# Two banks of attention maxima taken in one VectorE instruction, with a chain step behind it

## The edit

The two banks become one tile `ps2`. PE raises one semaphore, after the fourth matmul. DVE takes both banks with one TENSOR_REDUCE of 1024 columns (two banks, two heads each) and does the chain step behind it. Everything that waited for two semaphores waits for one.

```diff
-        ps = [pb(f"ps{i}", [128, 512]) for i in range(2)]
+        ps2 = pb("ps2", [128, 2, 512])
+        ps = [ps2[:, i, :] for i in range(2)]
...
                 if u:
-                    pe.wait_ge(s("max0_done"), u)
-                    pe.wait_ge(s("max1_done"), u)
+                    pe.wait_ge(s("max_done"), u)
                 for i in range(2):
                     for e in range(2):
                         ins = mm(ps[e][:, L * i:L * i + L], ...
-                        if i == 1:
-                            ins.then_inc(s(f"max{e}_filled"), 1)
+                ins.then_inc(s("max_filled"), 1)
...
-            def maximum(b, n, e):
+            def maximum(b, n):
                 g, lt = divmod(n, LT)
-                dve.wait_ge(s(f"max{e}_filled"), NS * b + n + 1)
+                dve.wait_ge(s("max_filled"), NS * b + n + 1)
                 if b and n % (NS // 2) == 0:
                     dve.wait_ge(s("shift_ready"), 2 * (b - 1) + n // (NS // 2) + 1)
-                nc.vector.tensor_reduce(nm[:, lt, e, 2 * g:2 * g + 2], ps[e][:, :].rearrange("p (h l) -> p h l", h=2),
-                                        AX.X, ALU.max, negate=True).then_inc(s(f"max{e}_done"), 1)
+                nc.vector.tensor_reduce(nm[:, lt, :, 2 * g:2 * g + 2], ps2[:, :, :].rearrange("p e (h l) -> p e h l", h=2),
+                                        AX.X, ALU.max, negate=True).then_inc(s("max_done"), 1)
...
                     if real(t + 1):
-                        maximum(t + 1, n, 0)
+                        maximum(t + 1, n)
                     chain(chain_steps(t, n))
-                    if real(t + 1):
-                        maximum(t + 1, n, 1)
...
             def shift(b, hf):
-                for e in range(2):
-                    pool.wait_ge(s(f"max{e}_done"), NS * b + 4 * hf + 4)
+                pool.wait_ge(s("max_done"), NS * b + 4 * hf + 4)
```

More of the change, by code:

```diff
@@ L189, in cond_seq_program @@
                   6: pst[1][:, 2:4, :].rearrange("p a l -> p (a l)"), 7: m7}
-        up_bank = [pst[0][:, 0:2, :].rearrange("p a l -> p (a l)"), pst[0][:, 2:4, :].rearrange("p a l -> p (a l)"), ps[0][:, :], ps[1][:, :]]
+        up_bank = [pst[0][:, 0:2, :].rearrange("p a l -> p (a l)"), pst[0][:, 2:4, :].rearrange("p a l -> p (a l)"), ps[0], ps[1]]
         st_bank = [pst[0][:, 2 * i:2 * i + 2, :].rearrange("p a l -> p (a l)") for i in range(2)]
@@ L692, in _ @@
             pe.wait_ge(s("exp_done"), NS * B)
-            for i in range(2):
-                pe.wait_ge(s(f"max{i}_done"), NS * B)
+            pe.wait_ge(s("max_done"), NS * B)
             up_projection(0, 0)
@@ L951, in rotated_basis @@
                 dve.sem_inc(s("fq_ready"), 1)
-            def maximum(b, n, e):
+            def maximum(b, n):
                 g, lt = divmod(n, LT)
-                dve.wait_ge(s(f"max{e}_filled"), NS * b + n + 1)
+                dve.wait_ge(s("max_filled"), NS * b + n + 1)
                 if b and n % (NS // 2) == 0:
                     dve.wait_ge(s("shift_ready"), 2 * (b - 1) + n // (NS // 2) + 1)
-                nc.vector.tensor_reduce(nm[:, lt, e, 2 * g:2 * g + 2], ps[e][:, :].rearrange("p (h l) -> p h l", h=2),
-                                        AX.X, ALU.max, negate=True).then_inc(s(f"max{e}_done"), 1)
+                nc.vector.tensor_reduce(nm[:, lt, :, 2 * g:2 * g + 2], ps2[:, :, :].rearrange("p e (h l) -> p e h l", h=2),
+                                        AX.X, ALU.max, negate=True).then_inc(s("max_done"), 1)
             def shift(b, hf):
-                for e in range(2):
-                    dve.wait_ge(s(f"max{e}_done"), NS * b + 4 * hf + 4)
+                dve.wait_ge(s("max_done"), NS * b + 4 * hf + 4)
                 if b:
```

## The computation

```python
h = _modulate(_layernorm(x), shift_msa, scale_msa)
q, k, v = split(h @ W_qkv + b_qkv)                 # 16 heads of 9
scores = jnp.einsum('blhd,bmhd->bhlm', q * scale, k)
attn = jax.nn.softmax(scores, axis=-1)
x = x + gate_msa * (einsum('bhlm,bmhd->blhd', attn, v) @ W_proj + b_proj)
h = _modulate(_layernorm(x), shift_mlp, scale_mlp)
x = x + gate_mlp * (gelu(h @ W_fc1 + b_fc1) @ W_fc2 + b_fc2)
U, _ = jnp.linalg.qr(P)                            # 144 x 64
R = expm(skew(silu(cond) @ W.T + b))               # one 64 x 64 per batch
z = x @ U
out = x + (z @ R - z) @ U.T
```

## Where the time went without the edit

| what | us |
|---|---|
| median of 3 runs | 371.62 (369.65 to 375.18) |
| the profiled execution | 374.48, its span 372.6 |
| PE busy | 293.7 (79% of the span) |
| DVE busy | 244.6 (66%) |
| ACT busy | 139.5 (37%) |
| POOL busy | 120.9 (32%) |

### One profiled run, no edit

The page is one execution under the profiler, slowest core; times in us unless marked ns, Lnnn a source line. Parts: engine busy times, 40 slices in busy tenths (PEclk is TensorE's granted clock), DMA queues, the critical chain, the costliest instruction groups (busy, mean ns, idle before and its releaser), DMA issues.

```text
span 372.6 us, 7520 instructions
## 1 busy us (share of the span) xinstructions
PE 293.7 (79%) x2613; PEld 175.5 (47%) x2613; DVE 244.6 (66%) x778; ACT 139.5 (37%) x254; POOL 120.9 (32%) x309
## 2 busy tenths in 40 slices
PE   2888966887977868797889787989767988978764
PEld 1333522444434444463545544655445565657553
DVE  6857567667768768859889888863344554544443
ACT  2111112487575545435555455555212141200000
POOL 5812803305208284225262242324555100100000
PEclk9999999999999898979999999999998999956555
DMA  4833321221622312302212100000000000000004
GB/s 117 266 84 106 84 65 24 53 79 43 199 43 55 93 39 51 82 18 60 74 48 58 42 3 4 3 3 2 1 3 0 0 2 1 2 0 0 2 1 127
DMA packets 20285, 17.99 MB, mean 48 GB/s; under 512 B 3541, under 2 KB 18087, under 8 KB 20122
## 3 DMA queue, kind: packets, MB, share of 16 engines
q1 hardware_dynamic: 19638, 16.38, 16.5%
q10 hardware_dynamic: 610, 1.14, 1.0%
HBM read 12.32 MB, written 4.81 MB: 46 GB/s over the span
## 4 chain that ended last, share of the span: by engine, by line
PE 46%; DVE 34%; issue 7%; SPq 4%; ACT 3%; POOL 1%; DMA 0%; DVEq 0%; ACTq 0%; POOLq 0%
DVE nm L959 13%; PE m L666 7%; PE m L495 4%; PE ps L455 4%; PE pst L269 4%; PE m L291 4%; DVE gp L766 4%; PE pst L386 3%; DVE gm L767 2%; PE m L275 2%; PE pst L648 2%; PE pst L270 2%; PE ps L648 2%; SPq L259 2%; PE pst L476 2%
## 5 line engine op out<-in xcount | busy, mean ns | idle before, releaser
L959 DVE TENSOR_REDUCE nm<-ps 128x2 f32<-128x512 f32 x128 | 87.7, 689 | 35.1 <-PE ps L455 31.6
L1197 ACT ACTIVATE pex<-pst 128x1024 f32<-128x1024 f32 x64 | 65.6, 1025 | 39.3 <-PE pst L476 38.3
L455 PE MATMUL ps<-ks,qs 54*128 54x256 bf16 x256 | 28.3, 300 | 28.2 <-DVE nm L959 27.9
L796 DVE TENSOR_SCALAR pm<-m 64x1 f32<-64x1 f32 x64 | 13.6, 213 | 40.6 <-PE m L291 40.0
L495 PE MATMUL m<-pex,ve 128*32 128x256 f32 x512 | 37.4, 413 | 0.0
L1541 POOL TENSOR_TENSOR xin<-xin,res 128x288 f32<-128x288 f32 x16 | 12.7, 792 | 60.6 <-DVE res L989 60.6
L291 PE MATMUL m<-qst,ident 64*64 64x64 f32 (+42 forms) x128 | 20.5, 239 | 15.0 <-DVE qst L802 15.0
L455 PEld LDWEIGHTS ps<-ks,qs 54*128 54x128 bf16 x256 | 10.6, 99 | 42.0 <-issue 36.2
L275 PE MATMUL m<-gm,ident 64*64 64x65 f32 x126 | 24.0, 278 | 7.0 <-DVE gm L767 4.0
L476 PE MATMUL pst<-qs,ks 56*128 56x256 bf16 x256 | 26.5, 286 | 2.8 <-DMA qs<-nmT 1.8
L291 PEld LDWEIGHTS m<-qst,ident 64*64 64x64 f32 x128 | 13.3, 146 | 29.3 <-DVE qst L802 21.5
(11 more groups left out here) (270 smaller groups left out, 574.7 us busy)
## 6 DMA issues: line engine op xcount, KB each, us to landing
scr_qk<-parts SPq DMA_DIRECT2D x24, 144.0 KB, 2.0
qs<-scr_qk SPq DMA_DIRECT2D x96, 36.0 KB
ks<-scr_qk SPq DMA_DIRECT2D x72, 36.0 KB
gates<-scr_ada SPq DMA_DIRECT2D x2, 576.0 KB, 6.0
out_dram<-xin SPq DMA_DIRECT2D x8, 144.0 KB, 2.0
wr<-in_L_cond_W_dram SPq DMA_DIRECT2D x1, 1134.0 KB
xin<-in_x_dram SPq DMA_DIRECT2D x1, 864.0 KB, 5.0
ks<-scr_qk ACTq DMA_DIRECT2D x24, 36.0 KB
```

Of the source, the lines that this page charges most:

```text
L455: ins = mm(ps[e][:, L * i:L * i + L], qs[64 * e:64 * e + KS, b % 3, 2 * g + i, 128 * lt:128 * lt + 128], ks[64 * e:64 * e + KS, b % 3, 2 * ...
L959: nc.vector.tensor_reduce(nm[:, lt, e, 2 * g:2 * g + 2], ps[e][:, :].rearrange("p (h l) -> p h l", h=2), AX.X, ALU.max, negate=True).then_ ...
L1197: nc.scalar.activation(pex[:, n % 4, :, :], pst[0][:, :, :], ACT.Exp, scale=ATT_SCALE).then_inc(s("exp_done"), 1)
```

## Measured

The kernel now needs 3.3% less time.

The changed kernel takes 359.85 us (median of 4 executions, 358.22 to 361.19) against 371.54 (369.65 to 375.18): ratio 0.9672, 95% interval 0.9585 to 0.9759, so 9.0 to 15.4 us less. The forecast was 360.0. The profiled execution took 358.22, its span 356.2.

What follows compares the result with a forecast made beforehand. The bound was taken to be a loop in which PE and DVE wait for each other, with the chain step inside. Gains of 1.8 + 2.5 + 1.4 + 5.1 + 1.3 - 0.4 = 11.7 off 371.62 gave 360.0 us, range 349 to 370.

Steps and rivals of the forecast that it cites:

- The take: DVE's maxima from PSUM: one take of 1024 columns lasts 1.23, saving 0.15 busy time and 0.07 of occupation a step.
- third rival: DVE's take over two banks costs more than two takes; at 1.65 the kernel is slower by 2%, 379; chance 0.09.
- The release: PE may fill again 1.38 after the take's start, with the chain step (0.74) no longer ahead of it.
- semaphores: One wait and one increment fewer per step on PE and DVE: between 0 and 0.15, taken as 0.
- The head start: DVE now waits for the fourth matmul instead of beginning with bank 0: costs 0.1 a step where DVE is otherwise idle.
- The wait that comes: PE's chain matmul waits up to 0.4 for the previous chain step; 5 to 10 us in all, pieces under 0.5.
- The sum: Gains by turn add to 11.7 us, with each step as long as its busier engine; turn 4 at 22.4.
- turns -1 and 0: PE is slower with little attention work, so the loop sets most steps: gain 5.1 of 11.5 idle.
- Turn 2: SP's queue of row shifts and small rows sets its end, so it still ends at about 24: gain 0.
- The -0.4 for a slower PE: In turn 2, a loss of 0.4 if PE slows down after the longer stop.
- First rival: All of PE's 27.9 wait for the maxima goes and nothing else is late: 343.7; chance 0.10.
- Second rival: The later chain step on DVE is blocked more by POOL's long instructions, taking 8.4 back: 368.4; chance 0.26.

Runs made afterwards that it cites:

- e3: The changed kernel with two takes of 512 columns, one behind the other, instead of one of 1024; one tile and one release stay: 357.76 us, ratio 0.9632.
- e1: The kernel before with only the chain step moved behind both takes; two banks, two semaphores and two takes stay: 362.32 us, ratio 0.9747.
- e7: The changed kernel with PE's chain matmul moved from behind the maxima to the end of its step: 371.39 us, ratio 0.9927.
- e8: The changed kernel with PE's chain matmul moved behind the weighted sums in even steps only: 362.37 us, ratio 0.9761.
- e4: The changed kernel with SP issuing the row shifts ahead of the small rows in turns 1 and 2: 358.64 us, ratio 0.9609.
- e5: The kernel before with SP issuing the row shifts ahead of the small rows in turns 1 and 2: 370.50 us, ratio 0.9978.
- e6: e4 with GpSimd's masking moved from the end of turn 2 to turn 3: 354.92 us, ratio 0.9481; in a second set 356.31 us, ratio 0.9469.

## Looking back

### Why the prediction was right

- **The take**: 1.22 against 1.23 forecast from a slope between two VectorE reads of PSUM; VectorE is held 1.14 (1.15 forecast). That the slope fitted (1.07 ns a column; between the two takes it is 1.04) is partly luck, as it came from two different instructions. The third rival (a take dearer than two) falls: e3's two takes last 1.29. Its price was somewhat high: it put a longer take on the path in nearly every step outside turns 1 and 2, and e3's 0.07 a take cost 0.3 a turn, as in four or five of eight steps.
- **The release**: 1.28 after the take's start, not 1.38. A refill follows a take's end by 0.06 in this row, and not by 0.15. That is not this row alone: wherever PE waits for a maximum in the turns, the refill comes 0.14 or 0.15 after the take's end in the kernel before and in e1, with two semaphores, and 0.05 to 0.07 after it in the changed kernel and in e3, with one. The one exception in the changed kernel (0.14) and the one in e3 (0.15) are step 0 of turn 0, where PE waits for a second semaphore, that of the loads. The prediction put the semaphores at 0, "since the waits that stay are met last"; they are 0.09 a hand-over.
- **The head start**, 0.1 a step: not told apart. e1 keeps it and e3 doesn't, but e3 has the shorter hand-over; in turns 4 to 6 they take 63.46 and 63.40, so the two cancel or count for nothing.
- **The wait that comes**: 8.1 us in 20 places on the page, but 4.0 in 5 places were there before, in the prologue. The change's own part is about 4 in 15 places, less than the 5 to 10 that were forecast for a new wait; nearly all are of 0.20 to 0.23, one of 1.00, where all were to be under 0.5. Whether they cost anything is not shown: e7 took most of them away and made VectorE wait instead, and e8 left the five of turns 4 and 5 in place.
- **The sum**: turn 4 was forecast at 22.4 and took 22.30. Turns 3 to 6 came within about 0.1 us each, in the trace that has the clock of the one before; in the second trace turn 3 gains 2.9 and turn 4 0.4. The mis-sized term is turns -1 and 0, 7.1 instead of 5.1, at a lower clock. PE's idle time there fell by 4.9 (from 11.5 to 6.6), which is what the term counted; the other 2.2 are PE's busy time (40.22 to 38.03), for which there was no term. As the profile models the ends of matmuls, this split is rough. That "PE is slower here" its row doesn't show: the granted clock was 1.00. e1, the order alone, gains 5.7 there (51.69 - 45.98). The sum in the trace is therefore 15.0 up to the MLP, not 11.7. That the medians differ by just 11.7 is partly luck: the profiled execution of before lies 2.9 above its median and that of after 1.6 below its own, the interval is 9.0 to 15.4, and in the second set the medians differ by 14.7 (372.99 and 358.33).
- **Turn 2** "still ends at about 24": 24.04, by the queue, with 4.59 of wait for the shifts, and 1.02 at the end of turn 1 (a wait of 4 to 6, and over 1, were forecast). e4 and e5 show the cause: with the other order 20.07 here, a gain of 4.0, and 1.3 in the kernel before. The -0.4 for a slower PE there came as +0.4; no row had given that term its size, and the granted clock of turn 2 was 0.93 before and after.
- **First rival** (343.7, all of PE's wait goes and nothing is late): the wait for the maxima did fall by 21.3, and the path gained 15.0 to 16.4; the shifts took 4.6 back, and gm about 4.
- **Second rival** (VectorE and GpSimd exclude each other more often): fell. The long case in turn 4, to the earlier trace rows:

```profile
178.19 1.64 POOL L1514 TENSOR_TENSOR qkr<-qk,parts 96x768 f32<-96x768 f32 x1 [4.24 <-issue]
...
178.94 0.90 DVE L764 SCALAR_TENSOR_TENSOR gp<-gm,gp,below 64x1 f32<-64x1 f32 x1
```

VectorE's instruction starts 0.75 after GpSimd's and both end at 179.83 to 179.84, so the later start made the block shorter, 0.90 where it was 1.51. There is still one long case a turn with a split (the longest, 1.94, in turn 2, where PE waits for the shifts anyway), and L764's mean fell from 332 to 293 ns. The Trainium skill (SBUF — State Buffer, section Who interferes with whom) says that whoever holds the shared ports keeps them for the whole instruction; the trace agrees, to 0.01 us. What counts is how much of the holder's instruction is left, and that argument against the rival was in the prediction with too little weight (0.26). It isn't all that counts: the block of 1.94 in turn 2 is longer than either of GpSimd's instructions there.

```profile
123.52 1.27 POOL L1465 TENSOR_TENSOR wpart<-wrest,wpart 17x576 bf16<-17x576 f32 x1
...
124.47 1.94 DVE L764 SCALAR_TENSOR_TENSOR gp<-gm,gp,below 64x1 f32<-64x1 f32 x1
...
124.76 1.63 POOL L1514 TENSOR_TENSOR qkr<-qk,parts 96x768 f32<-96x768 f32 x1
```

VectorE's instruction started while L1465 ran, L1514 followed at once, and VectorE's ended at 126.41, with the end of L1514 (126.39). It did not get in between the two.

### What to carry to other kernels

When two engines wait for each other in turns, write down what stands between release and release, and move whatever isn't part of the loop behind the release, before thinking of cheaper instructions: here the order gave 3.4 of the 4.4 us that turns 4 to 6 lost, and the merged instruction in the wrong order cost 2%. Then look for the queue that no engine's speed enters: it costs little while the loop is slower (1.3 us of turn 2 in e5) and takes the gain once the loop is open (4.0 in e4). And a result that is wanted late can still be needed early by what stands behind it in another engine's order (e7).

### What the runs showed of the hardware that I had not expected

Executions of the changed kernel on one core differ by up to 2% (356.21 to 363.03 us), and in its two traces TensorE's granted clock differs with them: the same MLP took 117.4 at 0.81 and 121.4 at 0.79, and turn 4 took 22.30 at 1.00 and 23.77 at 0.93. An edit worth 1 to 4 us in the turns is lost in that, in the time and at the start of the next stage alike: the MLP of e6 started at 231.5 in one trace and 235.5 in the other, and e5's started 4.4 ahead of the kernel before with nothing gained in time. What told such edits apart were turns at the same granted clock: turns 4 to 6 at 1.00 took 62.44, 62.48 and 62.44 in the three kernels whose take is the changed kernel's (it, e6 and e8), and 63.40 in e3.

The lower clock also goes with SP's order. In the eight traces that keep it, before and after the change, turn 3 ran at a mean granted clock of 0.68 to 0.88; in four of the five that issue the shifts ahead of the small rows it ran at 1.00, in the fifth at 0.88. So the move may spare a stretch at the lower level besides the wait. That the stop for the shifts is the cause is not shown.
